# Pieces of the context's third and fourth share are handled in slots 17, 19, 24 and 26 in place of 18, 19, 21 and 22

## The chip, the cores and the metric

The program runs on all 8 cores of one Trainium2 chip. Each core computes 128 of the 1024 output rows by itself, and no core waits for another. The metric is the device time in microseconds (us) of the slowest core; lower is better. In this text PE is TensorE, DVE is VectorE, ACT is ScalarE, POOL is GpSimd and SP is SyncE.

## The reference

Two decoder layers over `x` (2 x 512 x 1024) and a context `ctx_4096` (2 x 1024 x 1024). Only the first attention and the quantised product with the context matter here:

```python
# layer 0, attention: 32 heads of 32, rotary positions, causal, plus 10 learned prefix rows
q, k, v = split(x @ w_attn.T);  q, k = rope(q), rope(k)
y = softmax(causal(q k^T / sqrt(32))) v  +  gating * softmax(q ak^T / sqrt(1024)) av
x = layernorm(x + y @ w_proj.T)
# layer 0, product with the context, both sides quantised
q1 = fake_quant(x);  q2 = fake_quant(ctx_4096)     # round(clip(x / s + z, 0, 255)) and back
x = layernorm(x + q1 @ q2)
# then: dense layer with LoRA experts, multi-query attention, cross-attention, quantised SwiGLU,
# each with a residual sum and a layernorm
```

The context's 1024 rows are quantised while the first attention still runs, since they don't depend on it.

## The kernel before, in words

`stage_attention0` computes the attention for all 512 rows of the core's sequence. Each float32 operand is kept as a float16 high part and a float16 low part, and a product is three float16 products. The work is written as a list of **slots**. Every engine runs its own loop over the same slots `s`, in order, and in each slot issues its share; semaphores hold the loops together. A round is 16 slots and handles 4 heads. From slot 16 on, each slot starts one **unit** (called u0, u1, ... here): one head for one tile of 128 query rows. In each round the first four units have 128 keys, the next four 512, then 384, then 256 (`ORDER = (0, 3, 2, 1)`). What happens to unit u, by slot, on each engine:

- slot 16+u (pairs of units, even slots): PE makes the scores (L361), once `exp_lo`, the count of units whose low part is done, has reached u-2; DVE adds the mask and takes the row maximum (L573).
- slot 17+u: ACT takes the exponential twice, into `probs` (L531) and with the row sum (L532). The ring of `probs` has six places, so ACT first waits until the transpose of unit u-6 has landed.
- slot 18+u: DVE makes the low part (L76) and counts `exp_lo`.
- slot 19+u: SP issues the transpose of the probabilities by DMA, `probsT<-probs` (L241).
- slot 23+u: PE multiplies the transposed probabilities with the values (L293 to L295), once that transpose has landed.

Beside this, PE projects the next round's q, k and v (L318), ACT evacuates them (L487, L488) in the slot after a tile is done, POOL rotates q and k (L731 to L739), and in slots 10 and 2 of a round PE turns the rotated tiles (L345), after which ACT and DVE make `qkT` (L492, L76); the first scores of a round need them.

The context's rows come in eight **pieces** of 128 rows (512 KB each), piece 0 to piece 7, and after them eight pieces of `w_proj`. SP loads a piece into one of two buffers (`xo` for even pieces, `xoT` for odd ones, L248); ACT scales each half of it (L503), DVE clips (L628) and rounds it (L630), and counts `p_done`. `PREP_AT` says in which slot each half is handled: ACT's part comes at the end of slot s, DVE's at the end of slot s+1. `LOAD_AT` is derived from it: when the second half of a piece is handled in slot s, SP issues the load of the piece after next in slot s+4, behind that slot's transpose:

```python
LOAD_AT = {s + LOADS: n + STAGING for s, parts in PREP_AT.items() for n, h in parts if h and n + STAGING < PIECES}
```

So piece 2 is loaded in slot 16, piece 3 in slot 17, piece 4 four slots after piece 2 is done with, and piece 5 four slots after piece 3. The halves of piece 4 are handled in slots 28 and 29, those of piece 5 in slots 30 and 32, in both kernels. SP issues in order, so a transpose or a load that waits holds up all behind it.

Of the kernel before, what the change touches and what calls it, by code (L numbers as in the profile page):

```python
# [84 lines left out]
def stage_attention0(nc, m, d):  # L85
    with ExitStack() as ctx:
# [82 lines left out]
        def window(s, lag):  # L169
# [19 lines left out]

        PIECES = 2 * KT  # L190
        AT_FIRST = 4
        PREP_AT = {12: ((0, 0), (0, 1)), 13: ((1, 0), (1, 1)), 18: ((2, 0),), 19: ((2, 1),), 21: ((3, 0),), 22: ((3, 1),)} | \
            {ROUND * (1 + n // 2) + ((12, 13), (14, 16))[n % 2][h]: ((n + AT_FIRST, h),)
             for n in range(PIECES - AT_FIRST) for h in range(2)}
        LOAD_AT = {s + LOADS: n + STAGING for s, parts in PREP_AT.items() for n, h in parts if h and n + STAGING < PIECES}

# [10 lines left out]
        def w_at(s):  # L207
            return W_AT if s >= ROUND else W_FIRST
# [17 lines left out]
        with nc.Block() as block:  # L226
# [245 lines left out]
            def _(act):  # L472
                def weights(lg, n):
                    if lg < 2:
                        act.wait_ge(w_in[n], 16 * (lg + 1))
                    else:
                        act.wait_ge(w_soft[n], 16 * (lg - 1))
                    if lg >= 2:
                        act.wait_ge(pre_ready, 2 * (lg - 1))
                    at = slice(n * WK, (n + 1) * WK)  # L480
                    act.activation(w_h[:, lg % 2, at, :], w_st[:, at, :], ACT.Copy, scale=WS).then_inc(w_hi, 1)  # L481
# [13 lines left out]
                def piece(n, h):  # L495

                    cols = slice(h * HALF, (h + 1) * HALF)
                    act.wait_ge(p_in[n % STAGING], 16 * (n // STAGING + 1))
                    rows = p_st[n % STAGING][:, cols]
                    if n < KT:  # L500
                        if n == 0:
                            act.wait_ge(q_step, 5)
                        act.activation(rows, rows, ACT.Identity, bias=m.q2_zp[:, 0:1], scale=m.q2_inv[:, 0:1])\  # L503
                            .then_inc(c_affine, 1)
                    else:
                        act.activation(m.s1h[:, n - KT, cols], rows, ACT.Copy, scale=WS).then_inc(p_hi, 1)
# [14 lines left out]
                for s in range(SLOTS):  # L521
# [26 lines left out]
                    if at in w_at(s) and s // ROUND + 1 < NG:  # L548
                        weights(s // ROUND + 1, w_at(s).index(at))
                    for part in PREP_AT.get(s, ()):  # L550
                        piece(*part)
# [9 lines left out]
            def _(dve):  # L561
# [60 lines left out]
                def piece(n, h):  # L622
                    cols = slice(h * HALF, (h + 1) * HALF)
                    rows = p_st[n % STAGING][:, cols]
                    if n < KT:

                        dve.wait_ge(c_affine, 2 * n + h + 1)
                        dve.tensor_scalar(rows, rows, 0.0, 255.0, ALU.max, ALU.min).then_inc(c_clipped, 1)  # L628
                        dve.wait_ge(c_clipped, 2 * n + h + 1)
                        dve.tensor_scalar(m.qb[:, n, cols], rows, MAGIC, MAGIC + 128.0, ALU.add, ALU.subtract).then_inc(p_done, 1)  # L630
                    else:
                        dve.wait_ge(p_hi, 2 * (n - KT) + h + 1)
                        split_lo(dve, m.s1l[:, n - KT, cols], rows, WS, m.s1h[:, n - KT, cols]).then_inc(p_done, 1)
# [17 lines left out]
                def quant_constants():  # L651
                    dve.wait_ge(q_in, 16 * 4)
                    for out, src in ((m.q1_inv, m.q1_scale), (m.q2_inv, m.q2_scale)):
                        dve.reciprocal(out[:, :], src[:, :]).then_inc(q_step, 1)
                    for out, src in ((m.q1_off, m.q1_zp), (m.q2_off, m.q2_zp)):
                        dve.tensor_scalar(out[:, :], src[:, :], -1.0, 128.0, ALU.mult, ALU.add).then_inc(q_step, 1)
                    dve.tensor_tensor(m.q_scale[:, :], m.q1_scale[:, :], m.q2_scale[:, :], ALU.mult).then_inc(q_step, 1)
                    dve.wait_ge(q_step, 5)
                    dve.scalar_tensor_tensor(out=m.q_off[:, :], in0=m.q1_off[:, :], scalar=float(C), in1=m.q2_off[:, :],
                                             op0=ALU.mult, op1=ALU.mult).then_inc(q_step, 1)  # L660

                for s in range(SLOTS):
# [33 lines left out]
                    if s == QUANT_AT:  # L696
                        quant_constants()
                    for part in PREP_AT.get(s - 1, ()):
                        piece(*part)
# [1234 lines left out]
```

## Time and profile before

| | us |
|---|---|
| median of 3 runs | 615.55 (593.73 to 644.13) |
| profiled execution, its time | 595.8 |
| its span on the slowest core (core 0) | 594.0 |
| spans of the eight cores | 578.1 to 594.0 |
| PE busy on core 0 | 517.2 (87%) |
| DVE busy | 442.8 (75%) |
| ACT busy | 339.7 (57%) |
| POOL busy | 245.0 (41%) |

The profiled execution's time is 1.8 us over its span. The attention stage fills the first 298 us of it on core 0, and its slots 16 to 34 lie between 36 and 84 us. All times within the trace are counted from the start of the core's span. Each core has its own trace; where no core is named, it is core 0.

### The profile page before, as it was taken

Reading aid. Unit: us, or ns where it says so; the run is one execution under the profiler, and the core shown is the slowest. Engines: PE = TensorE matmul, PEld = TensorE weight load, DVE = VectorE, ACT = ScalarE, POOL = GpSimd, SP = SyncE. Lnnn points to the kernel's source line nnn. Section 1 sums busy time; section 2 is a strip of 40 time slices with the busy share of each in tenths; the row PEclk is TensorE's granted clock in tenths of the full one; section 3 lists DMA queues with packets and bytes.
Section 4 is the critical chain, followed back from the end, with each engine's and each line's share of the span. In section 5 each row is a group of like instructions: output and inputs, shape, how many; then the busy total and the mean of one; then the engine's idle time right before and its main releaser. Section 6 shows DMA issues by size and latency. Waiting matters only on the chain. (4 is left out here: it accounts for less than half of the span.)

```text
span 594.0 us, 13157 instructions; the slowest of 8 cores (578.1 to 594.0 us)
## 1 busy us (share of the span) xinstructions
PE 517.2 (87%) x4798; PEld 314.7 (53%) x4798; DVE 442.8 (75%) x1124; ACT 339.7 (57%) x814; POOL 245.0 (41%) x320
## 2 busy tenths in 40 slices
PE   3878789999999999987988999989969896998972
PEld 1443545555555556543544555555856674894430
DVE  2657959898989897968757888786358796775665
ACT  3558769797979797767515321331249893666120
POOL 0473857778787875220000022123337750405200
PEclk9997979999999999997999999999998899789978
DMA  8866999998988967976914160000399903359300
GB/s 207 257 157 133 167 171 150 198 168 178 176 173 170 203 123 150 219 124 126 189 46 151 34 250 1 2 1 0 133 361 255 314 4 132 154 213 212 73 0 35
DMA packets 101552, 86.29 MB, mean 145 GB/s; under 512 B 90096, under 2 KB 91504, under 8 KB 99952
## 3 DMA queue, kind: packets, MB, share of 16 engines
q1 hardware_dynamic: 98832, 72.47, 52.3%
q0 software_dynamic: 2464, 12.85, 8.9%
q8 instruction: 38, 0.62, 0.5%
q14 instruction: 26, 0.21, 0.2%
q10 hardware_dynamic: 192, 0.13, 0.1%
HBM read 66.29 MB, written 0.52 MB: 112 GB/s over the span
## 5 line engine op out<-in xcount | busy, mean ns | idle before, releaser
L318 PE MATMUL bank<-wb_h,xT 128*128 128x384 f16 x512 | 151.3, 341 | 12.5 <-DVE wb_l L76 10.6
L531 ACT ACTIVATE a_probs<-bank,a_nmax 128x128 f16<-128x128 f32 (+3 forms) x128 | 68.5, 535 | 33.6 <-DVE a_nmax L573 27.8
L318 PE MATMUL bank<-wb_l,xT 128*128 128x384 f16 x256 | 87.2, 341 | 0.0
L573 DVE CUSTOM_DVE_ANT_0 bank<-bank,a_bias 128x128 f32<-128x128 f32 (+3 forms) x128 | 60.5, 511 | 23.5 <-PE bank L361 20.0
L318 PEld LDWEIGHTS bank<-wb_h,xT 128*128 128x128 f16 x512 | 51.4, 100 | 48.9 <-DVE wb_l L76 12.7
L532 ACT ACTIVATE bank<-bank,a_nmax 128x128 f32<-128x128 f32 (+3 forms) x128 | 65.4, 511 | 0.0
L76 DVE SCALAR_TENSOR_TENSOR a_probs<-bank,a_probs 128x128 f16<-128x128 f32 (+3 forms) x128 | 61.0, 481 | 0.5 <-ACT bank L532 0.4
L731 POOL TENSOR_TENSOR a_t<-a_qk,a_cos 128x256 f32<-128x256 f32 x32 | 25.5, 798 | 73.7 <-ACT a_qk L487 53.1
L293 PE MATMUL bank<-a_v_h,a_probsT 128*128 128x32 f16 x320 | 38.3, 180 | 9.3 <-DVE yT_l L76 5.2
L293 PEld LDWEIGHTS bank<-a_v_h,a_probsT 128*128 128x128 f16 x320 | 27.4, 97 | 30.5 <-issue 14.7
L816 POOL TENSOR_TENSOR de_rstd<-de_ve,de_half 128x1 f32<-128x1 f32 x12 | 6.6, 549 | 84.2 <-DVE de_ve L797 84.2
L713 POOL TENSOR_TENSOR wb_l<-x,wb_h 128x768 f16<-128x768 f32 x24 | 39.4, 1644 | 2.0
L901 PE MATMUL bank<-wb_h,xT 128*128 128x512 f16 x128 | 39.4, 379 | 0.0
L294 PE MATMUL bank<-a_v_l,a_probsT 128*128 128x32 f16 x320 | 37.1, 177 | 0.0
L295 PE MATMUL bank<-a_v_h,a_probsT 128*128 128x32 f16 x320 | 37.1, 177 | 0.0
L735 POOL TENSOR_TENSOR a_t<-a_qk,a_sin 128x128 f32<-128x128 f32 x64 | 32.7, 530 | 0.0
L318 PEld LDWEIGHTS bank<-wb_l,xT 128*128 128x128 f16 x256 | 25.7, 100 | 10.3 <-issue 2.2
L361 PE MATMUL bank<-a_qkT_h 32*128 32x128 f16 (+3 forms) x128 | 20.1, 311 | 9.8 <-DVE a_qkT_l L76 7.4
L1014 ACT ACTIVATE de_e<-de_logit,de_nm 128x16 f32<-128x16 f32 x4 | 1.2, 307 | 47.2 <-DVE de_nm L1042 47.2
L532 ACT ACTIVATION_READ_ACCUMULATOR bank<-bank,a_nmax 128x1 f32 x128 | 28.2, 220 | 0.0
L294 PEld LDWEIGHTS bank<-a_v_l,a_probsT 128*128 128x128 f16 x320 | 27.3, 97 | 1.3
L481 ACT ACTIVATE wb_h<-x 128x768 f16<-128x768 f32 x32 | 27.0, 845 | 0.3 <-DMA x<-in_w_attn 0.2
(319 smaller groups left out, 1496.3 us busy)
## 6 DMA issues: line engine op xcount, KB each, us to landing
x<-in_w_attn POOLq DMA_DIRECT2D x24, 384.0 KB, 4.7
s<-in_w_q SPq DMA_DIRECT2D x1, 4096.0 KB, 14.1
l_s<-in_w_xq SPq DMA_DIRECT2D x4, 1024.0 KB, 10.3
l_s<-in_w_o SPq DMA_DIRECT2D x1, 4096.0 KB, 20.9
s<-in_w_xk SPq DMA_DIRECT2D x1, 4096.0 KB, 25.8
l_s<-in_ctxT SPq DMA_DIRECT2D x1, 4096.0 KB, 13.4
x<-in_w_attn SPq DMA_DIRECT2D x8, 384.0 KB, 8.7
l_s<-in_ctx_rows SPq DMA_DIRECT2D x1, 3072.0 KB, 9.8
```

What stands on the lines that cost most here:

```text
L76: return eng.scalar_tensor_tensor(out=out, in0=src, scalar=scale, in1=hi, op0=ALU.mult, op1=ALU.subtract)
L293: pe.matmul(out, lh, rh, start=start, stop=False)
L294: pe.matmul(out, lh, rl, start=False, stop=False)
L295: return pe.matmul(out, ll, rh, start=False, stop=stop)
L318: mm = pe.matmul(LIN[i % 2][:, 0:QKV], m.xT[:, i, k, int(p == 2), :], (w_l if p == 1 else w_h)[:, lg % 2, k, :], start=(n == 0), stop=(n = ...
L481: act.activation(w_h[:, lg % 2, at, :], w_st[:, at, :], ACT.Copy, scale=WS).then_inc(w_hi, 1)
L531: act.activation(probs[:, u % RING, 0:n], SC[u % 4][:, 0:n], ACT.Exp, bias=shift, scale=-1.0).then_inc(exp_hi, 1)
L532: act.activation(SC[u % 4][:, 0:n], SC[u % 4][:, 0:n], ACT.Exp, bias=shift, scale=-1.0, accum_out=tot[:, w % (2 * TT), 0, u % G:u % G + 1] ...
L573: dve.tensor_tensor_reduce(SC[u % 4][:, 0:n], SC[u % 4][:, 0:n], bias[:, T - n:T], -1.0, BIG, ALU.add, ALU.min, nmax[:, u % RING:u % RING ...
L713: pool.tensor_tensor(w_l[:, lg % 2, at, :], w_st[:, at, :], w_h[:, lg % 2, at, :], ALU.subtract).then_inc(w_lo, 1)
L735: pool.tensor_tensor(o2[:, :, :, z * h:(z + 1) * h], src[:, :, :, (1 - z) * h:(2 - z) * h], sn, ALU.mult).then_inc(rope_part, 1)
L901: mm = pe.matmul(bank(n, h)[:, :], lhs(k, int(z == 2)), (rhs_l if z == 1 else rhs_h)[:, k, halves(h)], start=(i == 0), stop=(last and i == ...
```

## The change

The halves of piece 2 are handled in slots 17 and 19 (before: 18 and 19), those of piece 3 in slots 24 and 26 (before: 21 and 22). Since `LOAD_AT` is derived from the table, the load of piece 5 moves from slot 26 to slot 30. The load of piece 4 stays in slot 23, and no other entry changes.

```diff
         PIECES = 2 * KT
         AT_FIRST = 4
-        PREP_AT = {12: ((0, 0), (0, 1)), 13: ((1, 0), (1, 1)), 18: ((2, 0),), 19: ((2, 1),), 21: ((3, 0),), 22: ((3, 1),)} | \
+        PREP_AT = {12: ((0, 0), (0, 1)), 13: ((1, 0), (1, 1)), 17: ((2, 0),), 19: ((2, 1),), 24: ((3, 0),), 26: ((3, 1),)} | \
             {ROUND * (1 + n // 2) + ((12, 13), (14, 16))[n % 2][h]: ((n + AT_FIRST, h),)
              for n in range(PIECES - AT_FIRST) for h in range(2)}
         LOAD_AT = {s + LOADS: n + STAGING for s, parts in PREP_AT.items() for n, h in parts if h and n + STAGING < PIECES}
```

On SP, in slots 22 to 30, the second load in these rows (into `xoT`) is that of piece 5. The transposes of 8 blocks are those of u4 to u7, those of 6 blocks are u8 to u11.

```order
@@ -29,6 +29,6 @@
 L248 DMA xo<-in_ctx_rows 128x1024
 L241 DMA_TRANSPOSE a_probsT<-a_probs 128x8x128 x3
+L241 DMA_TRANSPOSE a_probsT<-a_probs 128x6x128 x4
 L248 DMA xoT<-in_ctx_rows 128x1024
-L241 DMA_TRANSPOSE a_probsT<-a_probs 128x6x128 x4
 L241 DMA_TRANSPOSE a_probsT<-a_probs 128x4x128 x3
 L248 DMA xo<-in_ctx_rows 128x1024
```

The load of piece 5 moves behind the four transposes of u8 to u11.

On ACT, in slots 17 to 19, L503 is the first half of piece 2, the two pairs of L531 and L532 are u0 and u1, and L492 makes the high part of the turned q and k that the scores of u4 need.

```order
@@ -26,7 +26,7 @@
 L532 ACTIVATE bank,a_tot<-bank,a_nmax 128x128
 L481 ACTIVATE wb_h<-x 128x768
-L531 ACTIVATE a_probs<-bank,a_nmax 128x128
-L532 ACTIVATE bank,a_tot<-bank,a_nmax 128x128
 L503 ACTIVATE xo<-xo,q_zp,q_inv 128x512
+L531 ACTIVATE a_probs<-bank,a_nmax 128x128
+L532 ACTIVATE bank,a_tot<-bank,a_nmax 128x128
 L492 ACTIVATE a_qkT_h<-bank 128x2x256
```

The exponentials of u1 now stand between piece 2's first half and the turned q and k.

On DVE, in slots 22 to 25 of the kernel before: L628 and L630 are the two halves of piece 3, the two `a0_probs` rows of L76 the low parts of u5 and u6.

```order
L628 TENSOR_SCALAR xoT<-xoT 128x512
L630 TENSOR_SCALAR qb<-xoT 128x512
L76 SCALAR_TENSOR_TENSOR a0_probs<-bank3,a0_probs 128x512
L76 SCALAR_TENSOR_TENSOR a0_apT_l<-bank0,a0_apT_h 40x512
L684 TENSOR_REDUCE a0_tot<-a0_aprobs 128x4x4
L628 TENSOR_SCALAR xoT<-xoT 128x512
L630 TENSOR_SCALAR qb<-xoT 128x512
L76 SCALAR_TENSOR_TENSOR a0_probs<-bank4,a0_probs 128x512
L573 ISA bank2,a0_nmax<-bank2,a0_bias 128x384
```

The same place of DVE in the changed kernel, up to the low part of u7 and the first half of piece 3:

```order
L76 SCALAR_TENSOR_TENSOR a0_probs<-bank3,a0_probs 128x512
L76 SCALAR_TENSOR_TENSOR a0_apT_l<-bank0,a0_apT_h 40x512
L684 TENSOR_REDUCE a0_tot<-a0_aprobs 128x4x4
L76 SCALAR_TENSOR_TENSOR a0_probs<-bank4,a0_probs 128x512
L573 ISA bank2,a0_nmax<-bank2,a0_bias 128x384
L573 ISA a0_nmax 128x1
L573 ISA bank3,a0_nmax<-bank3,a0_bias 128x384
L573 ISA a0_nmax 128x1
L76 SCALAR_TENSOR_TENSOR a0_v_l<-bank1,a0_v_h 128x128
L76 SCALAR_TENSOR_TENSOR a0_probs<-bank5,a0_probs 128x512
L628 TENSOR_SCALAR xoT<-xoT 128x512
L630 TENSOR_SCALAR qb<-xoT 128x512
```

The low parts of u5, u6 and u7 no longer have a piece ahead of them; piece 3 follows them.

## Rows read from the trace of the kernel before

**Rows 1.** The windows view of core 0: start and end, length, busy us (instructions) of each engine.

```profile
36.00:42.70 6.70, 5.25 (x41) 2.85 (x40) 3.31 (x16) 2.60 (x9) 5.55 (x12) 1.00 0.93 214
46.00:53.60 7.60, 7.01 (x37) 2.54 (x37) 5.99 (x17) 6.58 (x18) 5.19 (x7) 0.55 0.39 95
60.80:71.70 10.90, 10.90 (x158) 7.26 (x160) 10.17 (x32) 9.45 (x26) 9.66 (x12) 1.00 1.04 190
76.00:81.00 5.00, 4.86 (x34) 2.67 (x34) 1.99 (x5) 4.29 (x14) 3.15 (x5) 0.52 0.95 211
120.00:240.00 120.00, 116.38 (x1355) 69.40 (x1354) 105.92 (x343) 97.94 (x288) 86.43 (x120) 1.00 0.88 168
```

**Rows 2.** Spans and granted clock: the cores view, three of the eight cores.

```profile
core 0: 594.0 us, clock 0.953
...
core 2: 592.5 us, clock 0.949
...
core 6: 590.6 us, clock 0.955
```

**Rows 3.** Timeline, ACT around piece 2's first half; start, length, idle before and releaser.

```profile
39.32 0.36 ACT L531 ACTIVATE a_probs<-bank,a_nmax 128x128 f16<-128x128 f32 x1
...
44.30 0.81 ACT L503 ACTIVATE xo<-xo,q_zp,q_inv 128x512 f32<-128x512 f32 x1 [4.27 <-DMA xo<-in_ctx_rows]
45.02 0.57 ACT L492 ACTIVATE a_qkT_h<-bank 128x512 f16<-128x512 f32 x1
45.50 0.36 ACT L531 ACTIVATE a_probs<-bank,a_nmax 128x128 f16<-128x128 f32 x1
...
46.09 0.81 ACT L503 ACTIVATE xo<-xo,q_zp,q_inv 128x512 f32<-128x512 f32 x1
```

**Rows 4.** Timeline, PE: the instructions that waited over 0.4 us, 40 to 77 us.

```profile
46.38 0.39 PE L361 MATMUL bank<-a_qkT_h 32*128 32x512 f16 x2 [3.65 <-DVE a_qkT_l L76]
...
56.80 0.34 PE L361 MATMUL bank<-a_qkT_h 32*128 32x384 f16 x2 [0.45 <-DVE a_probs L76]
...
60.80 0.34 PE L361 MATMUL bank<-a_qkT_h 32*128 32x384 f16 x2 [0.77 <-DVE a_probs L76]
...
76.14 0.21 PE L293 MATMUL bank<-a_v_h,a_probsT 128*128 128x32 f16 x1 [4.18 <-DMA a_probsT<-a_probs]
```

**Rows 5.** L248 and L241 on SP, one issue each: piece 5, then u9.

```profile
L248 SPq DMA_DIRECT2D xoT<-in_ctx_rows x1: 570/570/570, 62.1 to 62.1; - x1
DMA to landing us min/median/max: 4.9/4.9/4.9
...
L241 SPq DMA_TRANSPOSE a_probsT<-a_probs x1: 1238/1238/1238, 64.0 to 64.0; - x1
DMA to landing us min/median/max: 12.1/12.1/12.1
```

**Rows 6.** L241 on SP: u11, its issue (min/median/max ns) and time to landing.

```profile
L241 SPq DMA_TRANSPOSE a_probsT<-a_probs x1: 4979/4979/4979, 67.4 to 67.4; - x1
...
DMA to landing us min/median/max: 11.3/11.3/11.3
```

**Rows 7.** Timeline, ACT and POOL: piece 5, u14, u15, evacuation and rotation.

```profile
69.21 0.88 ACT L503 ACTIVATE xoT<-xoT,q_zp,q_inv 128x512 f32<-128x512 f32 x1
69.92 0.54 ACT L531 ACTIVATE a_probs<-bank,a_nmax 128x256 f16<-128x256 f32 x1
...
76.18 0.47 ACT L531 ACTIVATE a_probs<-bank,a_nmax 128x256 f16<-128x256 f32 x1 [5.26 <-DMA a_probsT<-a_probs]
...
77.00 0.38 ACT L487 ACTIVATE a_qk<-bank 128x256 f32<-128x256 f32 x1
...
79.27 0.79 POOL L739 TENSOR_TENSOR a_r<-a_t 128x256 f32<-128x256 f32 x1
```

**Rows 8.** Timeline, PE and ACT: turning q and k in slot 34, and its evacuation.

```profile
82.59 0.60 PE L345 MATMUL bank<-ident,a_r 128*128 128x128 f32 x4
...
83.23 0.60 ACT L492 ACTIVATE a_qkT_h<-bank 128x512 f16<-128x512 f32 x1 [2.33 <-PE bank L345]
```

**Rows 9.** Core 2: u11 on SP, and ACT's L492 of slot 35.

```profile
L241 SPq DMA_TRANSPOSE a_probsT<-a_probs x1: 2530/2530/2530, 63.7 to 63.7; - x1
DMA to landing us min/median/max: 6.7/6.7/6.7
...
73.06 0.60 ACT L492 ACTIVATE a_qkT_h<-bank 128x512 f16<-128x512 f32 x1 [1.17 <-PE bank L345]
```

## The prediction

> **What bounds the kernel now.** I read the windows first. In the steady part of the attention, from 120 to 240 us, PE is busy 116.38 of 120 us: whatever delays PE before that is not made up later, it is carried to the end [rows 1]. The cores don't wait for each other, so each carries its own delay, and the slowest decides; core 0 ends at 594.0, core 2 at 592.5, core 6 at 590.6 us [rows 2]. So the question is only what the change does to PE's idle time and clock between 36 and 90 us, where the moved steps lie. The list of PE's waits shows four gaps there: 3.65 us before the scores of u4 (slot 20), 0.45 and 0.77 us before the scores of u8 and u10, and 4.18 us for the transpose of u9 [rows 4]. After each of the two long gaps PE's clock is at its lower level, 1.2 GHz: 0.55 granted from 46 to 53.6 us and 0.52 from 76 to 81 us, against 1.00 before and between [rows 1].
>
> **Piece 2, slot 18 to 17.** The first long gap comes from a load. ACT had done u1 at about 40.0 us and then sat 4.27 us for piece 2, which landed at 44.30; behind it came L492 at 45.02, then DVE's low part, then PE at 46.38 [rows 3, 4]. The load is issued in slot 16 in both kernels, so it lands at the same time. Now ACT stops for it before u1 instead of after: when it lands, ACT has the half piece (44.30 to 45.02, 0.72 us), then u1 (one unit of this size takes from 45.50 to 46.09, 0.59 us), then L492. So the turned q and k, and PE with them, come 0.59 us later. DVE's clip and rounding of the half go ahead of the low part of q and k too, but they are done while ACT is at u1, up to some 0.2 us. I take **+0.7 us**, between 0.5 and 1.1. Nothing covers it: PE is idle there already.
>
> **Piece 3, slots 21, 22 to 24, 26.** Same instructions, later. On DVE they stood ahead of the low parts of u5 and u6, and so of u7 too; the scores of u8 wait for u5's, those of u10 for u7's, which cost PE 0.45 and 0.77 us [rows 4]. Without them those 1.22 us may go. But the same work comes back before the low parts of u8 and u10, while DVE is busy 10.17 of the 10.90 us from 60.8 to 71.7 [rows 1], so part of it is handed back. Between -1.2 and 0, I take **-0.7 us**. It cancels the first term.
>
> **Piece 5's load, slot 26 to 30.** This is the term that matters, and it follows from the derived table, not from the moved steps. Before, SP issued the load at 62.05, and it landed 4.9 us later, at 67.0 [rows 5]; ACT took the piece in slot 30 at 69.21 without a wait [rows 7]. Now SP reaches it behind the transpose of u11. That was issued at 67.4, its issue alone took 4.98 us, and it landed 11.3 us later, at 78.7 [rows 6]. ACT wants the piece at about 69.2 as before. So ACT stops in slot 30 until the load lands, and u14, u15 and the evacuation of q and k stand behind it.
>
> When does it land? Earliest: u11 at 67.4 takes a short issue of 1.2 us like u9's, and the load lands 4.9 us on as before [rows 5, 6]: 73.5 us. Latest: u11's issue ends at 72.4, and the load takes the 12.1 us that u9 took [rows 5]: 84.5 us. Between them I take the time at which u11 landed before, 78.7: by then SP's queue had moved the load and the four transposes, and it has the same bytes to move now, only with the load last. The trace shows an order of that sort: u9, issued 1.9 us after the load of piece 5, landed 9.1 us after it (76.1 against 67.0) [rows 5].
>
> The Trainium skill (DMA: Bandwidth & Descriptors, Queues, rings and completion order) says that on each DMA engine descriptors are consumed in ring order, though completion of whole transfers need not be in order. The trace agrees so far as that load and u9 show it. By the ring order the load can't overtake u8 to u11, which gives the 78.7 above; by the looser completion order it could land a little before u11, and the sum would shrink by as much.
>
> From landing to the turned q and k: the half piece takes 0.71 us (69.21 to 69.92), u14 and u15 0.82 each (76.18 to 77.00), the rotation ends at 79.27 + 0.79 = 80.06, 3.88 us after u15 began, so 0.71 + 0.82 + 3.88 = 5.4 us to the last rotation, and 0.64 us more for PE's turning (82.59 to 83.23): 6.0 us in all [rows 7, 8]. On core 0 L492 would start at 78.7 + 6.0 = 84.7 in place of 83.23 [rows 8]: **+1.5 us**. It is that little because the gap for u9 is there already: PE had been idle till 76.14 and then slow, and that wait now lies beside the new one. With one transfer less ahead of it u9 lands earlier, by up to the load's own 4.9 us, but the scores of u18 need the low part of u15, and that waits for ACT. On core 2 u11 landed at 63.7 + 6.7 = 70.4, so L492 comes at 76.4 in place of 73.06, **+3.3 us** [rows 9]. There the wait for u9 was short, and less of the new one is hidden.
>
> **The clock.** Five slow microseconds (76 to 81) cost at most half of them, 2.5 us [rows 1]. The slow stretch now comes after the new wait, not after u9's. Most of it lies beside the chain ACT to POOL, which is the later one. I take +0.5, between 0 and +2.5.
>
> **Sum.** Core 0: 0.7 - 0.7 + 1.5 + 0.5 = +2.0, ending at 596.0. Core 2: 0.7 - 0.7 + 3.3 + 0.5 = +3.8, ending at 596.3, the slowest [rows 2]. The profiled execution took 595.8, 1.8 over its span, so 596.3 + 1.8 = **598 us**. That is 2.3 over the profiled time, or 0.4%. The three runs before spread from 593.73 to 644.13 with a median of 615.55, 19.75 over the profiled one; nothing in the change touches what makes that spread. A run like the profiled one and the fastest gives 598, one like the median 618. I forecast the former, since two of the four times lie within 2.1 us of each other there.
>
> **Rivals.** First, **the load lands early and the transposes gain**. If SP is not held at u11's issue because its queue is emptier, the load lands at 73.5, L492 comes at 79.5 in place of 83.23, -3.7 us, and with the scores' full 1.2 us and no second slow stretch core 0 ends some 4.5 us early: 591 us, or 592 by the slower of the others. It decides at a landing of 77.2 on core 0 (83.23 - 6.0). For it: the load is 512 KB less ahead of u8 to u11. Against it: u11's own issue took 4.98 us, and POOL's weight loads share the DMA. Even whole it is under 1%.
>
> Second, the other side, **the load falls behind a full queue and the stall spreads**. Landing at 84.5 makes L492 come at 90.5, +7.3 us on core 0, and the slow clock after so long a gap costs its whole 2.5: about +10, or 606. To be slower by 2% it needs 12 us, which is a landing past 86.5. For it: the issue of u11 was held 4.98 us already. Against it: nothing that the trace shows took longer than u9's 12.1 us, and the bytes are the same. A second round of it would need the loads of pieces 6 and 7 to be late too, and those are issued in slots 33 and 36 and wanted only from slot 44 on.
>
> Third, **the change does nothing that shows**: piece 3's halves are covered either way, and the load lands by 72 because the weight loads happen to fall elsewhere. Then the terms are 0.7 - 0.7 and about 0: 596 us.
>
> **How the numbers follow.** A measurement of this kernel can tell about 2% from no change. The late load with 1 to 8 us: 0.7, 598 us. The early landing: 0.1, 592. No effect: 0.14, 596. The spreading stall: 0.06, 606, of which half goes past 2%. All but this last part is within 2%: same 0.95, slower 0.03, faster 0.02. The range takes in the early landing, 592, and at its top the same sum against the median, 618, with the 3 us more that separate the +2.0 of core 0 from a full 4 to 5 on the slowest core: 621. The stall, 606, lies within it.
>
> **What the changed profile would show.** A wait of ACT L503 on `DMA xoT<-in_ctx_rows` of 6 to 10 us on every core near 62 to 80 us, where there is none now; the wait of ACT L531 for a transpose gone, since it is hidden behind it; piece 5 issued after u11 and landing at 77 to 80 on core 0; the wait of piece 2 before u1 and about 0.6 us longer; the 0.45 and 0.77 us before the scores gone or smaller; the steady part unchanged. If L503 has no such wait, the main term is wrong, and with it the sign. If the wait is over 12 us, or waits for a piece recur in the next rounds, the price is wrong.

## The result, and the profile after

| | before | changed |
|---|---|---|
| median of 20 runs, us | 595.41 (590.54 to 644.13) | 597.85 (593.28 to 644.60) |
| ratio, 95% interval | | 1.0048 (1.0024 to 1.0071) |
| profiled execution, us | 595.8 | 598.99 |
| slowest core, its span | core 0, 594.0 | core 3, 597.2 |

The changed kernel is slower by 0.48% (0.24 to 0.71), some 2.9 us; the interval excludes no change, and lies well within 2%. The median of 615.55 that the forecast had came of two long executions, 615.55 and 644.13, of a kind that the changed kernel has too (612.12 and 644.60, with granted clocks of 0.86 to 0.91 and of 0.79 to 0.80 on one die), and with 20 runs the median is 595.41, next to the profiled execution's 595.8.

The spans and clocks of the cores after, which answer to [rows 2]:

```profile
core 0: 578.8 us, clock 0.961
core 1: 591.6 us, clock 0.945
core 2: 586.6 us, clock 0.961
core 3: 597.2 us, clock 0.939
...
core 6: 581.0 us, clock 0.954
core 7: 591.8 us, clock 0.953
```

A core's place in this list goes largely with when piece 2 reaches it (here the four early cores end at 578.8 to 586.6 us, the four late ones at 587.9 to 597.2), and that changes from one execution to the next: on core 0 it landed at 44.30 before [rows 3] and at 38.72 now. So one core before against the same core after tells little. Below I compare distances that start at an event, on all eight cores.

**Piece 2 in slot 17.** The timeline of ACT on core 3 after, the slowest (start, length, idle before and releaser):

```profile
42.38 0.81 ACT L503 ACTIVATE xo<-xo,q_zp,q_inv 128x512 f32<-128x512 f32 x1 [2.11 <-DMA xo<-in_ctx_rows]
43.10 0.35 ACT L531 ACTIVATE a_probs<-bank,a_nmax 128x128 f16<-128x128 f32 x1
...
43.69 0.60 ACT L492 ACTIVATE a_qkT_h<-bank 128x512 f16<-128x512 f32 x1
```

From landing to L492 are 1.31 us, where [rows 3] had 45.02 - 44.30 = 0.72: the 0.59 us of u1 that were forecast. PE's waits on that core, which answer to [rows 4], and its windows, which answer to the second and last of [rows 1] (start and end, length, busy us and instructions of PE, PEld, DVE, ACT, POOL, granted clock, DMA share, GB/s):

```profile
45.07 0.39 PE L361 MATMUL bank<-a_qkT_h 32*128 32x512 f16 x2 [2.02 <-DVE a_qkT_l L76]
...
48.14 0.37 PE L388 MATMUL bank<-ident,a_avT 128*40 128x128 f32 x1 [0.78 <-issue]
```

```profile
45.00:53.00 8.00, 7.16 (x40) 2.82 (x41) 5.45 (x16) 5.21 (x14) 5.37 (x7) 0.59 0.39 90
53.00:60.00 7.00, 7.00 (x44) 3.54 (x42) 5.12 (x15) 6.21 (x15) 1.87 (x4) 0.74 0.99 173
```

The waits for u4's scores and the slow clock after them are there as before. The waits of 0.45 and 0.77 us before the scores of u8 and u10 [rows 4] are gone on core 3 and core 0; in their place PE waits 0.55 us for the product with the prefix on core 0. In the steady part, 120 to 240 us on core 0, PE is busy 116.83 us, as in [rows 1] (116.38).

What the forecast did not have is on DVE of the cores where piece 2 lands early. Core 2 after, where it landed at 38.09; the timeline of DVE, POOL, ACT and PE, put in order of time:

```profile
38.09 0.81 ACT L503 ACTIVATE xo<-xo,q_zp,q_inv 128x512 f32<-128x512 f32 x1 [0.60 <-DMA xo<-in_ctx_rows]
38.60 0.82 POOL L711 TENSOR_SCALAR x<-x 128x768 f32<-128x768 f32 x1
38.93 0.78 DVE L628 TENSOR_SCALAR xo<-xo 128x512 f32<-128x512 f32 x1 [0.36 <-ACT xo L503]
39.40 0.59 ACT L492 ACTIVATE a_qkT_h<-bank 128x512 f16<-128x512 f32 x1
39.51 1.69 POOL L713 TENSOR_TENSOR wb_l<-x,wb_h 128x768 f16<-128x768 f32 x1
39.74 1.74 DVE L630 TENSOR_SCALAR qb<-xo 128x512 bf16<-128x512 f32 x1
41.41 0.28 DVE L76 SCALAR_TENSOR_TENSOR a_probs<-bank,a_probs 128x128 f16<-128x128 f32 x1
41.61 0.67 DVE L76 SCALAR_TENSOR_TENSOR a_qkT_l<-bank,a_qkT_h 128x512 f16<-128x512 f32 x1
42.34 0.39 PE L361 MATMUL bank<-a_qkT_h 32*128 32x512 f16 x2 [2.03 <-DVE a_qkT_l L76]
```

ACT was done with the high part at 39.99, but DVE began the low part only at 41.61: ahead of it stood the rounding L630, which took 1.74 us where it takes 0.43 on its own, and ended 0.28 us after POOL's L713 (41.48 against 41.20). The like core of the kernel before, core 4, landing at 37.75:

```profile
37.98 0.82 POOL L711 TENSOR_SCALAR x<-x 128x768 f32<-128x768 f32 x1
38.76 0.60 ACT L492 ACTIVATE a_qkT_h<-bank 128x512 f16<-128x512 f32 x1 [0.19 <-PE bank L345]
38.89 1.64 POOL L713 TENSOR_TENSOR wb_l<-x,wb_h 128x768 f16<-128x768 f32 x1
39.39 0.69 DVE L76 SCALAR_TENSOR_TENSOR a_qkT_l<-bank,a_qkT_h 128x512 f16<-128x512 f32 x1 [1.35 <-ACT a_qkT_h L492]
39.99 0.82 DVE L628 TENSOR_SCALAR xo<-xo 128x512 f32<-128x512 f32 x1
40.14 0.39 PE L361 MATMUL bank<-a_qkT_h 32*128 32x512 f16 x2 [0.44 <-DVE a_qkT_l L76]
```

Here the low part goes first and runs its usual 0.69 us right beside L713. PE waits 0.44 us. From landing to the start of the low part, the mean over the eight cores went from 1.43 to 2.46 us. After, it is 1.93 to 1.94 on the four cores where the piece landed last (41.6 to 42.4 us, cores 1, 3, 5, 7), and 2.64 to 3.52 on the others.

**The load of piece 5 in slot 30.** SP on core 0 after (length of the issue in ns, min/median/max, first and last start, then time to landing), first the two loads from 60 to 75 us, then the seven transposes there, to be read beside [rows 5, 6]:

```profile
L248 SPq DMA_DIRECT2D xoT<-in_ctx_rows x1: 1310/1310/1310, 63.8 to 63.8; - x1
L248 SPq DMA_DIRECT2D xo<-in_ctx_rows x1: 570/570/570, 72.1 to 72.1; - x1
...
DMA to landing us min/median/max: 4.1/4.5/4.9
```

```profile
L241 SPq DMA_TRANSPOSE a_probsT<-a_probs x7: 1189/1207/1221, 61.1 to 74.1; - x7
...
DMA to landing us min/median/max: 2.4/4.7/5.7
```

On this core no transpose is held at its issue and none takes over 5.7 us, where u9 took 12.1 and u11 11.3 with an issue of 4979 ns. Over all eight cores, from 55 to 78 us, the longest takes 8.0 to 12.1 us to landing before and 5.1 to 6.2 after. So the load is not held back, and ACT waits for it all the same, being there sooner than it can come. ACT on core 0 and, below it, on core 3, to be read beside [rows 7, 8]:

```profile
68.75 0.81 ACT L503 ACTIVATE xoT<-xoT,q_zp,q_inv 128x512 f32<-128x512 f32 x1 [4.61 <-DMA xoT<-in_ctx_rows]
69.47 0.45 ACT L531 ACTIVATE a_probs<-bank,a_nmax 128x256 f16<-128x256 f32 x1
...
75.98 0.60 ACT L492 ACTIVATE a_qkT_h<-bank 128x512 f16<-128x512 f32 x1 [1.52 <-PE bank L345]
```

```profile
73.35 0.82 ACT L503 ACTIVATE xoT<-xoT,q_zp,q_inv 128x512 f32<-128x512 f32 x1 [4.09 <-DMA xoT<-in_ctx_rows]
...
80.48 0.60 ACT L492 ACTIVATE a_qkT_h<-bank 128x512 f16<-128x512 f32 x1 [1.42 <-PE bank L345]
```

The wait is on all cores: 4.61, 4.66, 7.03, 4.09, 4.62, 4.73, 4.40, 4.60 us. ACT's wait for a transpose (5.26 on core 0 [rows 7]) is gone on all eight.

**The yardstick for the experiments** is the time from ACT's first L503, in slot 12, to its L492 of slots 19, 27, 35 and 43, as a mean over the eight cores of the one profiled execution of each kernel. In the table also: from piece 2's landing to DVE's low part, and PE's wait for it. One such mean moves by up to 0.7 us between executions of work that two kernels share: up to slot 19 before, e1, e3, e6, e9, e10 and e12 do the same, and it lies between 11.17 and 11.87.

| kernel | slot 19 | slot 27 | slot 35 | slot 43 | 27 to 35 | landing to low part | PE's wait |
|---|---|---|---|---|---|---|---|
| before | 11.82 | 28.81 | 46.63 | 62.03 | 17.82 | 1.43 | 1.92 |
| changed | 12.09 | 29.48 | 48.04 | 63.73 | 18.56 | 2.46 | 2.34 |
| changed, again (e13) | 11.83 | 29.39 | 48.18 | 64.07 | 18.79 | 2.61 | 2.46 |
| e1 load 5 in slot 30 | 11.17 | 28.56 | 46.26 | 61.99 | 17.70 | 1.51 | 1.47 |
| e2 piece 2 in slot 17 | 12.03 | 30.14 | 48.13 | 63.52 | 17.99 | 2.54 | 2.48 |
| e11 the same, ACT's part alone | 11.66 | 28.80 | 45.92 | 61.32 | 17.12 | 1.94 | 1.88 |
| e10 changed, piece 2 as before | 11.44 | 28.22 | 46.01 | 61.66 | 17.79 | 1.50 | 1.13 |
| e3 piece 3 late, load 28 | 11.87 | 28.87 | 44.30 | 59.77 | 15.43 | 1.44 | 1.91 |
| e9 load 28 alone | 11.79 | 28.55 | 43.92 | 59.53 | 15.37 | 1.44 | 1.95 |
| e4 changed, load 28 | 11.96 | 29.36 | 44.28 | 59.79 | 14.92 | 2.62 | 2.51 |
| e5 piece 2 in 19, 20 | 10.37 | 29.62 | 45.38 | 60.79 | 15.76 | -0.58 | 0.44 |
| e6 load 30, piece 5 in 33, 34 | 11.23 | 28.22 | 42.56 | 61.26 | 14.34 | 1.53 | 1.40 |
| e12 e3 with piece 5 in 31, 32 | 11.56 | 28.41 | 43.90 | 59.44 | 15.49 | 1.40 | 1.45 |
| e8 all three moved late | 10.33 | 29.18 | 44.81 | 61.47 | 15.63 | -0.69 | 0.44 |

At slot 27 the kernels fall into two groups. The four with piece 2 in slot 17 on ACT and DVE (changed, e13, e2, e4) are at 29.36 to 30.14; the seven with it in slot 18 (before, e1, e3, e6, e9, e10, e12) are at 28.22 to 28.87. Taken apart by core, the two groups of kernels differ by 1.6 us on the four cores of each execution where the piece lands first, counted from the first L503 (28.67 against 27.11 on average), and by 0.6 on the four where it lands last (30.52 against 29.93).

### The profile page after: what moved, and what is told of

Its sections match the earlier page's. It is cut to its first block and busy times, and to the rows that moved or that the text cites. A ratio compares the mean times of both kernels' runs of the same rounds, so it can differ in the third digit from the quotient of the medians.

```text
span 597.2 us, 13157 instructions; the slowest of 8 cores (578.8 to 597.2 us)
## 1 busy us (share of the span) xinstructions
PE 522.3 (87%) x4798; PEld 316.0 (53%) x4798; DVE 442.4 (74%) x1124; ACT 339.5 (57%) x814; POOL 244.2 (41%) x320
## 5 line engine op out<-in xcount | busy, mean ns | idle before, releaser
L531 ACT ACTIVATE a_probs<-bank,a_nmax 128x128 f16<-128x128 f32 (+3 forms) x128 | 68.7, 537 | 30.3 <-DVE a_nmax L573 29.9
L532 ACT ACTIVATE bank<-bank,a_nmax 128x128 f32<-128x128 f32 (+3 forms) x128 | 65.6, 513 | 0.0
L76 DVE SCALAR_TENSOR_TENSOR a_probs<-bank,a_probs 128x128 f16<-128x128 f32 (+3 forms) x128 | 61.1, 480 | 0.6 <-ACT bank L532 0.4
L713 POOL TENSOR_TENSOR wb_l<-x,wb_h 128x768 f16<-128x768 f32 x24 | 39.5, 1644 | 2.0
L532 ACT ACTIVATION_READ_ACCUMULATOR bank<-bank,a_nmax 128x1 f32 x128 | 28.5, 222 | 0.0
L901 PE MATMUL bank<-s,yT_h 128*128 128x512 f16 x72 | 23.6, 412 | 5.4 <-DVE de_sums L1139 3.7
```

Of the source, the lines that this page charges most:

```text
L76: return eng.scalar_tensor_tensor(out=out, in0=src, scalar=scale, in1=hi, op0=ALU.mult, op1=ALU.subtract)
L531: act.activation(probs[:, u % RING, 0:n], SC[u % 4][:, 0:n], ACT.Exp, bias=shift, scale=-1.0).then_inc(exp_hi, 1)
L532: act.activation(SC[u % 4][:, 0:n], SC[u % 4][:, 0:n], ACT.Exp, bias=shift, scale=-1.0, accum_out=tot[:, w % (2 * TT), 0, u % G:u % G + 1] ...
L713: pool.tensor_tensor(w_l[:, lg % 2, at, :], w_st[:, at, :], w_h[:, lg % 2, at, :], ALU.subtract).then_inc(w_lo, 1)
L901: mm = pe.matmul(bank(n, h)[:, :], lhs(k, int(z == 2)), (rhs_l if z == 1 else rhs_h)[:, k, halves(h)], start=(i == 0), stop=(last and i == ...
```

## Experiments

Twelve experiments were run, one of them (e13) with the changed kernel itself, each twelve or thirteen times; the ratio is to the kernel before on the same chip. e1 to e4 shared one chip, e5, e6, e8 and e9 a second, e10 to e13 a third. In the diffs the table `PREP_AT` is cut to its entries for pieces 2 and 3, and `...` stands for what is unchanged.

### e1_late_load: only the load of piece 5 moves

```diff
-        LOAD_AT = {...}
+        LOAD_AT = {...}; LOAD_AT = {s: n for s, n in LOAD_AT.items() if n != 5} | {30: 5}
```

> Only the load of piece 5 moves, from slot 26 to slot 30; all pieces are handled where they were before. Theory A (the late load is the loss: ACT stops for it in slot 30, though the transposes of u9 to u11 land earlier): ACT L503 waits 4 to 7 us for the load on every core, the wait of L531 for a transpose is gone, and the kernel is 1 to 3 us slower than before, nearly the whole of the change. Theory B (the late load costs nothing, since the wait for u9 goes as the other comes; the loss is in the steps of pieces 2 and 3): the same waits swap, but the time is that of before within 0.5 us.

597.01 us, ratio 1.0011 (0.9979 to 1.0043). SP on its core 0, the loads and the eight transposes between 58 and 80 us:

```profile
L248 SPq DMA_DIRECT2D xoT<-in_ctx_rows x1: 573/573/573, 67.9 to 67.9; - x1
...
  ACT xoT L503: 5.7, 1
```

```profile
L241 SPq DMA_TRANSPOSE a_probsT<-a_probs x8: 1210/1258/2164, 58.4 to 70.8; - x8
...
DMA to landing us min/median/max: 2.9/5.9/7.8
```

The swap is complete: 5.7 us of waiting for the load in place of the waits for transposes (4.2 to 5.7 over the cores), and the stretch from slot 27 to 35 stays as it was, 17.70 against 17.82. By itself the late load costs nothing that can be measured. The interval, some -1.3 to +2.6 us, rules out the forecast's +3.3 of core 2, but not the +1.5 of core 0; against that one speaks the stretch in the trace.

### e2_piece2_early: only piece 2 moves

```diff
-        PREP_AT = {... 18: ((2, 0),), 19: ((2, 1),), 21: ((3, 0),), 22: ((3, 1),)} | \
+        PREP_AT = {... 17: ((2, 0),), 19: ((2, 1),), 21: ((3, 0),), 22: ((3, 1),)} | \
```

> Only the first half of piece 2 moves, from slot 18 to 17. Theory A: L503's wait for the load of piece 2 stands before u1, and the turned q and k of slot 19 come 0.6 us later on the cores that wait at all: +0.5 to +1.0 us in the end. Theory B (the wait is the same either way, or the cores' own spread at the start hides it): 0.

597.46 us, ratio 1.0028 (0.9993 to 1.0062); slot 27 comes 1.33 us later than before. DVE and POOL on its core 4:

```profile
41.25 0.43 DVE L628 TENSOR_SCALAR xo<-xo 128x512 f32<-128x512 f32 x1 [0.26 <-ACT xo L503]
41.35 1.83 POOL L713 TENSOR_TENSOR wb_l<-x,wb_h 128x768 f16<-128x768 f32 x1
41.72 1.74 DVE L630 TENSOR_SCALAR qb<-xo 128x512 bf16<-128x512 f32 x1
...
43.58 0.67 DVE L76 SCALAR_TENSOR_TENSOR a_qkT_l<-bank,a_qkT_h 128x512 f16<-128x512 f32 x1
```

L630 waits for the end of L713 here too. L713, which began while L628 ran, took 1.83 in place of 1.64. Behind it PE waited 1.61 us for u4's scores at 44.31 and 1.02 at 47.40, and its clock fell; the windows of the same core:

```profile
36.00:46.00 10.00, 8.39 (x76) 4.58 (x73) 5.88 (x19) 6.31 (x20) 7.17 (x13) 1.00 0.61 226
46.00:57.00 11.00, 9.98 (x55) 4.30 (x53) 8.77 (x25) 8.91 (x19) 3.91 (x5) 0.54 0.68 136
```

So a step forecast at 0.7 us shows some 1.3 in the traces. Its time alone, whose interval just takes in 1, does not prove it, and neither does the mean span of a core, 1.2 us over before with a standard error of 0.65; e10 does.

### e3_piece3_late: piece 3 moves, the load of piece 5 goes to slot 28

```diff
-        PREP_AT = {... 18: ((2, 0),), 19: ((2, 1),), 21: ((3, 0),), 22: ((3, 1),)} | \
+        PREP_AT = {... 18: ((2, 0),), 19: ((2, 1),), 24: ((3, 0),), 26: ((3, 1),)} | \
-        LOAD_AT = {...}
+        LOAD_AT = {...}; LOAD_AT = {s: n for s, n in LOAD_AT.items() if n != 5} | {28: 5}
```

> Only piece 3 moves, from slots 21 and 22 to 24 and 26; the load of piece 5 is put in slot 28, the first slot in which SP need not wait for piece 3's second half. Theory A (the moved steps give PE back part of the 0.45 and 0.77 us that it waited for low parts): -1 to 0 us from the steps, and ACT waits for the load of piece 5 for 1 to 4 us, less than with slot 30. Theory B (the steps only shift DVE's and ACT's load to slots 24 to 27, which are as full): the stretch from slot 19 to 27 is 0.3 to 0.6 us longer than before, and the kernel 1 to 2 us slower.

592.63 us, ratio 0.9941 (0.9901 to 0.9981), the lowest ratio of all, and the one kernel here whose time is shown to be below that of before. From slot 19 to 27 it takes 17.00 us, as before (16.99), so piece 3's new slots bring nothing there. From 27 to 35 it takes 15.43 in place of 17.82. The load of piece 5 and the eight transposes on core 0, between 59 and 74 us:

```profile
L248 SPq DMA_DIRECT2D xoT<-in_ctx_rows x1: 333/333/333, 65.6 to 65.6; - x1
...
  ACT xoT L503: 1.2, 1
```

```profile
L241 SPq DMA_TRANSPOSE a_probsT<-a_probs x8: 1190/1212/1352, 59.3 to 73.3; - x8
...
DMA to landing us min/median/max: 2.5/4.0/6.6
```

The load comes late enough that the transposes are less held up (the longest takes 6.5 to 8.0 us over the cores, against 8.0 to 12.1 before), and early enough that ACT waits less for it: 1.2 us on core 0, 1.2 to 4.0 and 2.3 on average over the cores, where the changed kernel has 4.8.

### e4_after_load28: the changed kernel with the load in slot 28

```diff
-        PREP_AT = {... 18: ((2, 0),), 19: ((2, 1),), 21: ((3, 0),), 22: ((3, 1),)} | \
+        PREP_AT = {... 17: ((2, 0),), 19: ((2, 1),), 24: ((3, 0),), 26: ((3, 1),)} | \
-        LOAD_AT = {...}
+        LOAD_AT = {...}; LOAD_AT = {s: n for s, n in LOAD_AT.items() if n != 5} | {28: 5}
```

> The changed kernel with one thing different: piece 5 is loaded in slot 28, not 30. Theory A: ACT's wait for the load in slot 30 shrinks by about two slots' time, 3 to 4 us, and some of the transposes' early landing is lost; the kernel is 1 to 2 us faster than the changed one, so within 1 us of before. Theory B: the load's slot doesn't matter, and the time is that of the changed kernel, 2 to 3 us over before.

597.60 us, ratio 1.0015 (0.9977 to 1.0054). Against e3, on the same chip, it differs by piece 2 alone: 1.0015 against 0.9941, and the mean span of a core is 2.6 us longer (standard error 0.6). So piece 2's step costs time beside the load in slot 28 as well. It is at 59.79 at slot 43 in its profiled execution, 2.2 us ahead of before, and yet not faster when timed: the profiled execution, at 592.47, was its fastest of twelve.

### e9_load28_alone: only the load moves, to slot 28

```diff
-        LOAD_AT = {...}
+        LOAD_AT = {...}; LOAD_AT = {s: n for s, n in LOAD_AT.items() if n != 5} | {28: 5}
```

> The kernel before with one thing different: the load of piece 5 is issued in slot 28, not 26. Theory A (the gain of the run with piece 3 late came from the load's new place between the transposes, not from piece 3's steps): the stretch from slot 27 to 35, 17.8 us before and 15.4 us there, is 15 to 16 us, and the kernel 2 to 3 us faster than before. Theory B (piece 3's steps in slots 24 and 26 made the gain): the stretch stays at 17 us or more and the time that of before within 1 us.

593.40 us, ratio 0.9968 (0.9933 to 1.0004). The stretch from 27 to 35 takes 15.37 us, the same as in e3. So the 2.4 us of e3 in that stretch come from where the load stands and not from piece 3. Over the whole kernel the interval just takes in 1; the mean span of a core is 2.1 us below before (standard error 0.4).

### e5_piece2_late: piece 2 in slots 19 and 20

```diff
-        PREP_AT = {... 18: ((2, 0),), 19: ((2, 1),), 21: ((3, 0),), 22: ((3, 1),)} | \
+        PREP_AT = {... 19: ((2, 0),), 20: ((2, 1),), 21: ((3, 0),), 22: ((3, 1),)} | \
```

> The opposite of the changed kernel's first step: the halves of piece 2 are handled in slots 19 and 20, behind the turned q and k of slot 19. Theory A (ACT's wait for piece 2 holds up the turned q and k, 0 to 4.7 us of PE's gap there): PE's wait for a_qkT_l falls from 1.9 us on average to under 1, the clock falls on fewer cores, and the kernel is 1 to 2 us faster than before. Theory B (the wait moves behind and delays the exponentials of u3 and u4 by as much): no gain, within 0.5 us.

594.94 us, ratio 1.0031 (0.9994 to 1.0067). My idea that the turned q and k should go ahead of the piece fell. PE's waits on its core 0:

```profile
38.62 0.39 PE L361 MATMUL bank<-a_qkT_h 32*128 32x512 f16 x2 [0.44 <-DVE a_qkT_l L76]
...
49.52 0.34 PE L361 MATMUL bank<-a_qkT_h 32*128 32x384 f16 x2 [2.76 <-DVE a_probs L76]
```

The first wait is down to 0.44 us on every core, but the scores of u8 wait 2.76 for the low part of a unit, since DVE's work on pieces 2 and 3 is now bunched ahead of it, with L630 again at 1.75 us beside POOL. Slot 19 is 1.45 us earlier than before, slot 27 0.8 us later.

### e6_load_and_piece5_late: the load in slot 30, piece 5 in 33 and 34

```diff
-        LOAD_AT = {...}
+        PREP_AT = {s: parts for s, parts in PREP_AT.items() if parts[0][0] != 5} | {33: ((5, 0),), 34: ((5, 1),)}; LOAD_AT = {...}; LOAD_AT = {s: n for s, n in LOAD_AT.items() if n != 5} | {30: 5}
```

> The kernel before with the load of piece 5 in slot 30 and its halves handled in slots 33 and 34 in place of 30 and 32, so that the load has three slots to land. Theory A (the late load costs by ACT's wait for it alone): no wait of L503 for the load and none of L531 for a transpose over 1 us; the stretch from slot 27 to 35 is 14 to 15 us, and the kernel is 2 to 4 us faster than before. Theory B (the transposes or PE bound that stretch anyway): 16 us or more, and under 1 us faster.

595.11 us, ratio 0.9997 (0.9959 to 1.0035). With neither wait, for transposes or for the load, on seven of the eight cores (core 1 has 2.2 us of each), the stretch from 27 to 35 is the shortest of all, 14.34 us. The next one gives it back: 18.70 from 35 to 43, where before has 15.40.

### e8_combined: piece 2 in 19, 20, piece 3 in 24, 26, load in 28, piece 5 in 32, 33

```diff
-        PREP_AT = {... 18: ((2, 0),), 19: ((2, 1),), 21: ((3, 0),), 22: ((3, 1),)} | \
+        PREP_AT = {... 19: ((2, 0),), 20: ((2, 1),), 24: ((3, 0),), 26: ((3, 1),)} | \
-        LOAD_AT = {...}
+        PREP_AT = {... if parts[0][0] != 5} | {32: ((5, 0),), 33: ((5, 1),)}; LOAD_AT = {...}; LOAD_AT = {... if n != 5} | {28: 5}
```

> Piece 2 in slots 19 and 20, piece 3 in 24 and 26, the load of piece 5 in slot 28 and its halves in slots 32 and 33. If the three effects add up: no wait for piece 5, PE's wait for a_qkT_l under 1 us, the time to slot 43's turned q and k 58 us or less against 62.0 before and 63.7 in the changed kernel, and the kernel 4 to 6 us faster than before. If they overlap, it is no faster than the best of the three alone.

597.02 us, ratio 1.0031 (0.9998 to 1.0064): no better, though each wait that it aims at is smaller. A wait taken away early in a round came back behind it, as in e5 and e6.

### e13_changed_again: the changed kernel, on the chip of the next three

```diff
-        PREP_AT = {... 18: ((2, 0),), 19: ((2, 1),), 21: ((3, 0),), 22: ((3, 1),)} | \
+        PREP_AT = {... 17: ((2, 0),), 19: ((2, 1),), 24: ((3, 0),), 26: ((3, 1),)} | \
```

> The changed kernel once more, on the same chip and beside the same runs of before as the three that follow. It should be 0.2 to 0.7% slower than before, with ACT L503 waiting 4 to 7 us for piece 5, no wait for a transpose over 1 us, and piece 2's landing to the low part of q and k 2.3 to 2.7 us on average (1.4 before).

596.30 us, ratio 1.0050 (1.0015 to 1.0085): the first result, 1.0048, once more. ACT waits 4.1 to 6.0 us for piece 5, and the low part comes 2.61 us after the landing. Its profiled execution, at 600.76, was its slowest of twelve, so its later slots in the table stand somewhat high.

### e10_change_without_piece2: the change, with piece 2 left in slot 18

```diff
-        PREP_AT = {... 18: ((2, 0),), 19: ((2, 1),), 21: ((3, 0),), 22: ((3, 1),)} | \
+        PREP_AT = {... 18: ((2, 0),), 19: ((2, 1),), 24: ((3, 0),), 26: ((3, 1),)} | \
```

> The changed kernel with piece 2's first half back in slot 18; everything else of the change stays, the load of piece 5 in slot 30 too. Theory A (piece 2's step costs 1 to 2 us, the late load and the freed transposes cancel): 1 to 2 us faster than the changed kernel, within 1.5 us of before; landing to low part 1.4 us. Theory B (the late load is the loss, piece 2's step is nothing): as slow as the changed kernel, 2 to 3 us over before.

593.90 us, ratio 1.0007 (0.9978 to 1.0036). It moves piece 3 and the load as the change does. Against e13 on the same chip it differs by one entry of the table, 18 for 17, and the mean span of a core, over the runs compared, is 585.50 (standard error 0.29) against 587.53 (0.43), so 2.0 us with a standard error of 0.5; before has 584.35 (0.31). So piece 2's entry is most of the loss. A rest of 1.15 us between e10 and before (standard error 0.4) may be piece 3 and the load; e10's time, 1.0007, doesn't show it. At slot 27 the two differ by 1.17 us (29.39 against 28.22), at slot 43 by 2.4.

### e11_act_half_only: piece 2 in slot 17 on ACT, unchanged on DVE

DVE's loop takes what slot s-1 lists; this puts piece 2's first half back to slot 19 there.

```diff
-        PREP_AT = {... 18: ((2, 0),), 19: ((2, 1),), 21: ((3, 0),), 22: ((3, 1),)} | \
+        PREP_AT = {... 17: ((2, 0),), 19: ((2, 1),), 21: ((3, 0),), 22: ((3, 1),)} | \
...
-                    for part in PREP_AT.get(s - 1, ()):
+                    for part in PREP_AT.get({18: -1, 19: 17}.get(s, s - 1), ()):
```

> Piece 2's first half moves to slot 17 on ACT alone; DVE still clips and rounds it in slot 19, behind the low part of q and k, so DVE's row is that of before. Theory A (of the 1.1 us by which the low part of q and k came later in the run with piece 2 in slot 17, 0.6 is u1's exponentials on ACT and the rest DVE's clip and rounding, which take 1.2 to 1.9 us instead of 0.43 where they meet POOL's weight steps): landing to low part 1.9 to 2.0 us on every core, none over 2.2, PE's gap there 0.5 us smaller than with both moved, and the time 0.5 to 1 us over before. Theory B (DVE's part is hidden): 2.5 us on average as with both moved.

593.43 us, ratio 0.9992 (0.9960 to 1.0024). DVE on its core 2:

```profile
39.18 0.69 DVE L76 SCALAR_TENSOR_TENSOR a_qkT_l<-bank,a_qkT_h 128x512 f16<-128x512 f32 x1 [0.20 <-ACT a_qkT_h L492]
39.78 0.58 DVE L628 TENSOR_SCALAR xo<-xo 128x512 f32<-128x512 f32 x1
40.40 0.43 DVE L630 TENSOR_SCALAR qb<-xo 128x512 bf16<-128x512 f32 x1
```

From landing to the low part it is 1.93 to 1.95 us on every core, so u1's 0.5 to 0.6 us on ACT are all there, and no core has the 2.6 to 3.7 of the changed kernel. Slot 27 is at 28.80, as before (28.81), against 30.14 in e2. The four cores where the piece lands first are at 27.05, among the kernels with piece 2 in slot 18 (27.11 on average); the four where it lands last are at 30.56, as with the entry (30.52), against 29.93 without, a difference that two executions alone can make. So in the trace ACT's half costs at most the 0.6 us on the late cores, and what costs on the early ones is DVE's clip and rounding ahead of the low part. The times point the same way (0.9992 and 1.0028), but those two were on different chips and their intervals overlap.

### e12_piece5_slot31: e3 with piece 5 in slots 31 and 32

```diff
-        PREP_AT = {... 18: ((2, 0),), 19: ((2, 1),), 21: ((3, 0),), 22: ((3, 1),)} | \
+        PREP_AT = {... 18: ((2, 0),), 19: ((2, 1),), 24: ((3, 0),), 26: ((3, 1),)} | \
-        LOAD_AT = {...}
+        PREP_AT = {... if parts[0][0] != 5} | {31: ((5, 0),), 32: ((5, 1),)}; LOAD_AT = {...}; LOAD_AT = {... if n != 5} | {28: 5}
```

> The fastest so far (piece 3 in 24 and 26, the load of piece 5 in slot 28) with piece 5's halves handled in slots 31 and 32 in place of 30 and 32. If ACT's remaining wait of 1.2 to 4.0 us for that load is on the path: the wait falls by about 1.5 us, the stretch from slot 27 to 35 from 15.4 to 14 to 15 us, and the kernel is 3 to 6 us faster than before. If the two halves in neighbouring slots hold up ACT and DVE by as much: no faster than 3.5 us.

594.09 us, ratio 0.9984 (0.9942 to 1.0027), so not shown to be better than before or than e3, which was on another chip. ACT's wait for the load fell to between nothing and 2.5 us, yet the stretch from 27 to 35 takes 15.49 us as against 15.43 in e3. So what is left of that wait is not what bounds the stretch.

## Why the prediction was right and wrong

The step that failed is the price of "the term that matters", piece 5's load at +1.5 to +3.3 us: it let the load wait behind a transpose held for 4.98 us, and the runs show no such hold (2.4 us is the longest issue of the changed kernel there) and a term of about nothing (e1, 1.0011). In its place stands piece 2, forecast at +0.7 and measured at 2.0 us (e10 beside e13). The time was near, 598 against a measured 597.85, and the 0.4% over the profiled execution that it was built from is the 0.48% measured; that is luck, as a term too high and one too low cancelled.

The base failed as well. The only median on hand for the kernel before was 615.55, beside which 598 reads as 17.55 us faster, though the prediction says that nothing in the change touches that spread; the change made the kernel 2.9 us slower. Of the frames that the prediction weighed, the profiled execution was the right one, as 20 runs show; the top of the range, 621, was owed to the other.

- **"Piece 2, slot 18 to 17: +0.7 us"** had its size wrong. Its ACT part came as written, 0.59 us. Its clause on DVE, "up to some 0.2 us", was wrong on the four cores where the piece lands early: there the clip and rounding hold the low part back by 0.7 to 1.6 us more than on the others (2.64 to 3.52 against 1.94). e10 beside e13 prices the entry at 2.0 us of a mean core's span, three times the term; e11 puts the early cores' part on DVE. I had taken the rounding at its usual length and had not looked at what POOL does at that moment. I had also read the gap on core 0 alone, where PE waited 3.65 us; on three of the eight cores it waited 0.44.
- **"Piece 5's load: the term that matters", +1.5 to +3.3.** The wait was there, on every core, as forecast in kind; its size was 4.1 to 7.0 us, mostly below the forecast 6 to 10. The price failed. In the forecast the load of core 0 lands at 78.7, which is 34.4 us after piece 2; it landed 30.0 us after piece 2 (68.75 and 38.72), 4.9 us after its issue as before. (Piece 2 itself landed 5.6 us earlier in this execution, so 78.7 and 68.7 don't compare.) It was not held up, because u11's issue of 4.98 us, by which I had held it back, was itself an effect of the load standing in front. This is the first rival's condition, an emptier queue; but its gain of 3.7 us did not come either, since the time that the transposes won is spent waiting for the load. From landing to L492 it took 7.1 to 7.2 us (68.75 to 75.98, 73.35 to 80.48), not 6.0, with 1.4 to 1.5 us in front of L492 for PE's turning.
- **"By the ring order the load can't overtake u8 to u11, which gives the 78.7".** The order held, but says nothing of when: behind transposes that flow, the load lands 4.9 us after its issue, as before. The rows that I reasoned from, [rows 5, 6], had been made by the very order that the change undoes.
- **"Piece 3: -0.7 us".** The waits of 0.45 and 0.77 us went where it said, and a wait of 0.55 came; from slot 19 to 27 e3 takes 17.00 against 16.99, e9, without the step, 16.76. So alone its effect is about 0, the upper bound given. Beside an early piece 2 it may be worth what was forecast: that stretch takes 18.10 in e2, without the step, and 17.39, 17.56 and 17.40 in the changed kernel, e13 and e4, which have it. That rests on one execution of e2.
- **The clock.** A slow stretch follows the long gap of u4 in both kernels (0.55 [rows 1], 0.59 after on core 3, 0.54 in e2 on core 4). The granted clock from 28 to 60 us, mean of the cores, was 0.953 before and 0.895 changed, 0.900 in e13 and 0.866 in e2, 0.948 in e11; but e1, which changes nothing before slot 26, has 0.908, and e10, with piece 2 back, 0.915. So these single executions don't tell what share of the loss is the clock.

**What stays open.** The gap at slot 27 comes to 1.2 us between e10 and e13, that of the spans to 2.0 us. Between 27 and 35 e13 loses another 1.0 us, which e4 against e3 does not show (14.92 against 15.43). In the profiled execution the slowest core of the changed kernel, core 3, is one of those with a late landing, where DVE meets nothing, and at slot 27 such cores are only 0.6 us late. In the timed runs the four slower cores and the four faster ones of e13 both end 1.9 us behind those of e10. So that piece 2's entry makes the slowest core slower is shown by e10 and e13; how it does so on cores that don't meet DVE's delay is not shown.

## What to carry to other kernels

Before a small operation is moved ahead of a critical one, look at what the engine that can stop its own, here POOL for DVE, is doing at that very time, and cost it as if it ended with that engine's instruction, not by its mean. The longest L630 of the kernel before took 0.84 us and the longest L628 1.30, so even the longest row of its kind was short of the 1.74. A latency read behind a queue belongs to the order of that queue: when the change reorders it, take the latency of a transfer that had nothing in front, and check whether the wait removed and the wait added are the same stretch of time. Where a table entry moves a load by itself, as here through a derived table, the load's slot is worth trying alone: slot 28 took 2.4 us from the round where 26 and 30 both left longer waits.

## What the runs showed of the hardware

**DVE and POOL stop each other.** In the traces of all kernels, from 24 to 112 us, L630 (TENSOR_SCALAR, 128x512, f32 to bf16 in SBUF) takes 0.43 us beside an idle POOL. It takes 1.74 to 1.75 in all 35 cases in which it starts while POOL's L713 (TENSOR_TENSOR of 128x768) runs, and ends 0.27 to 0.29 us after it. L628 ends 0.27 to 0.32 us after L713 in all 198 such cases; on core 4 of the changed kernel that made it 1.60 instead of 0.43. L76 of the turned q and k, which reads a PSUM bank, takes 0.67 to 0.69 beside L713 or not. The other way round, L713 takes 1.64 to 1.66 us, but 1.69 to 1.90 in all 96 cases in which L628 or L630 was there first (1.83 in e2). The Trainium skill (SBUF — State Buffer, Who interferes with whom) says that a DVE instruction in a two-port mode and a POOL instruction lock the shared pair of ports for their whole length, and that whoever issues first holds it while the other "fully blocks"; these traces agree, in both directions. As an estimate, the rule would have priced DVE's part of piece 2 at up to the 1.64 us of L713 on top of its own time; in the changed kernel the low part was held back by 0.7 to 1.6 us.

**A plain load in front of transposes delays them.** With the load of 512 KB in slot 26, ahead of four transposes, the longest transpose from 55 to 78 us takes 8.0 to 12.1 us to landing over the cores of before, and the longest issue 2.5 to 5.4 us. With only the load moved it takes 8.0 to 9.6 in slot 28 (e9) and 6.2 to 7.8 in slot 30 (e1), and 5.1 to 6.2 in the changed kernel. The load itself takes 4.2 to 5.9 us to land before, and 4.4 to 7.4 in the changed kernel.
